# Expert results scattered to tokens instead of gathered, bank drain one expert later, and the slot cell's matmuls issued in column halves

## The diff under test

Three things are changed. The result's way back: tokens' rows are scattered with a 129th number, the row of `ys_scratch` where the result belongs; it comes back with the rows and becomes the index `yidx`, by which GpSimd scatters the results, in nine pieces, while later experts run. Unused slots hold an index outside the tokens' rows, and the token rows of `ys_scratch` are filled with zeros, during the slot attention. At the end four plain loads bring the results. Then the banks: `RESULTS` gives the pieces, and VectorE takes a piece out one expert later. Last, all matmuls of the cell are issued as two halves of the weight columns. The 2176-column zero tile made at the start, and the store of it, are gone.

```diff
+ROW = D + 1
+RESULTS = (4, 8, 12, 16, 20, 24, 28, 30, 32)
@@ sync, slot attention
             for g in range(GROUPS):
+                if g:
+                    sp.wait_ge(z_pad, 2)
+                    rows = xe_dram[0:SLOTS, :].rearrange("(p n) d -> p n d", p=128)
+                    sp.dma_start(rows[:, :, 0:D], zero.unsqueeze(1).to_broadcast([128, ST, D])).then_inc(st_zero, 16)
+                    sp.dma_start(rows[:, :, D:ROW], nowhere.unsqueeze(2), allow_slow_non_contiguous=True).then_inc(st_zero, 16)
+                    sp.dma_start(ys_dram[0:TOP1 * T, :].rearrange("(p n) d -> p n d", p=128),
+                                 zero.unsqueeze(1).to_broadcast([128, TOP1 * NT, D])).then_inc(st_zero, 16)
@@ sync, end
-            for c in range(YC):
-                sp.wait_ge(yt_ev, c + 1)
-                j0, j1 = 4 * c, min(4 * c + 4, ST)
-                sp.dma_start(ys_dram[j0 * 128:j1 * 128, :].rearrange("(n p) d -> p n d", p=128), ysr[:, j0:j1, :]).then_inc(st_ys, 16)
+            sp.wait_ge(st_ys, 16 * ST)
+            for half_, (j0, j1) in enumerate(((0, 4), (4, NT))):
+                for k in range(TOP1):
+                    r0 = k * T
+                    sp.dma_start(yg[:, k, j0:j1, :], ys_dram[r0 + j0 * 128:r0 + j1 * 128, :].rearrange("(n p) d -> p n d", p=128)).then_inc(ld_yg[half_], 16)
@@ gpsimd, start
-            gp.memset(zero, 0.0).then_inc(const, 1)
-            gp.dma_start(xe_dram[0:SLOTS, :].rearrange("(p n) d -> p (n d)", p=128), zero).then_inc(st_zero, 16)
@@ gpsimd, end
-            gp.wait_ge(st_ys, 16 * YC)
-            for j in range(NT):
-                for k in range(TOP1):
-                    gp.indirect_dma_start(yg[:, k, j * 128:(j + 1) * 128], None, ys_dram,
-                                          bass.IndirectOffsetOnAxis(ap=gidx[:, k, j:j + 1].bitcast(U32), axis=0)).then_inc(ld_yg[j // 2], 16)
+            gp.wait_ge(y_row, 2)
+            for g in range(len(RESULTS)):
+                gp.wait_ge(yt_ev, g + 1)
+                for j in range(*slot_tiles(g)):
+                    gp.indirect_dma_start(ys_dram, bass.IndirectOffsetOnAxis(ap=yidx[:, j:j + 1].bitcast(U32), axis=0),
+                                          ysr[:, j, :], None).then_inc(st_ys, 16)
@@ vector, experts
+            for part in range(2):
+                v.wait_ge(ld_xe[part], 16)
+            v.tensor_copy(yidx[:, :], xe[:, :, D]).then_inc(y_row, 1)
...
-                if e % 4 == 3:
-                    g = e // 4
-                    v.wait_ge(ye_mm, e + 1)
-                    v.tensor_tensor(ysT[:, 4 * g * CAP:4 * (g + 1) * CAP].rearrange("p (c n) -> p c n", c=4),
+                if e - 1 in RESULTS:
+                    results(RESULTS.index(e - 1))
+            results(len(RESULTS) - 1)
@@ tensor, the cell
+            def by_columns(out, w, x, start=True, stop=True, **more):
+                for r0, r1 in ((0, COL), (COL, w.shape[1])):
+                    mm = pe.matmul(out[r0:r1], w[:, r0:r1], x, start=start, stop=stop, **more)
+                return mm
...
-                pe.matmul(ps[:, 1, 0:QS], UnN, pair_rows, start=True, stop=True)
+                by_columns(ps[:, 1, 0:QS], UnN, pair_rows)
...
-                pe.matmul(ps[:QS, bank, 0:256], slots_x[:, p, :],
-                          GI[:, :, :].rearrange("p a d -> p (a d)"), start=True, stop=True).then_inc(q_proj, 1)
+                by_columns(ps[:, bank, 0:256], slots_x[:, p, :], GI[:, :, :].rearrange("p a d -> p (a d)")).then_inc(q_proj, 1)
```

More of the change, by code:

```diff
@@ L172, in build_program @@
         posk = sb("posk", [128, TOP1, NT])
-        gidx = sb("gidx", [128, TOP1, NT], I32)
+        yidx = sb("yidx", [128, ST], I32)
         sidx = sb("sidx", [128, TOP1, NT], I32)
@@ L176, in build_program @@
         trash = sb("trash", [128, TOP1, NT])
-        hT = [sb(f"hT{k}", [128, FC * CAP + WIDE - CAP]) for k in range(2)] + [xln[:, 0:FC * CAP + WIDE - CAP]]
+        hT = [sb(f"hT{k}", [128, FC * CAP + WIDE - CAP]) for k in range(2)] + [xT[:, 0:FC * CAP + WIDE - CAP]]
         hx1 = sb("hx1", [128, FC, CAP])
@@ L199, in build_program @@
         msq = [msq2[:, k * CC * 128:(k + 1) * CC * 128] for k in range(2)]
-        zero = msq2[:, 0:SLOTS]
         padd6 = carve(CC // 2 * 128)
@@ L256, in build_program @@
         slot_sq = carve(2 * 128, "work").rearrange("p (a d) -> p a d", a=2)
+        zero = carve(D, "work")
+        nowhere = carve(ST, "work")
         late_w = region[:, :].rearrange("p (e c) -> p e c", c=2 * F1)
-        xtok = folded[:, 0:T].rearrange("p (n d) -> p n d", n=NT)
-        rtok = folded[:, T:2 * T].rearrange("p (n d) -> p n d", n=NT)
-        ysr = folded[:, 2 * T:2 * T + SLOTS].rearrange("p (n d) -> p n d", n=ST)
+        xrow = folded[:, 0:TOP1 * NT * ROW].rearrange("p (k n d) -> p k n d", k=TOP1, n=NT)
+        ysr = folded[:, TOP1 * NT * ROW:TOP1 * NT * ROW + SLOTS].rearrange("p (n d) -> p n d", n=ST)
+        rtok = xln[:, :].rearrange("p (n d) -> p n d", n=NT)
         xeT = ln_tiles[:, 0:SLOTS + WIDE - CAP]
         hx = [ln_tiles[:, SLOTS + WIDE - CAP:SLOTS + WIDE - CAP + FC * CAP].rearrange("p (c n) -> p c n", c=FC), hx1[:, :, :],
-              xln[:, FC * CAP + WIDE - CAP:2 * FC * CAP + WIDE - CAP].rearrange("p (c n) -> p c n", c=FC)]
+              xT[:, FC * CAP + WIDE - CAP:2 * FC * CAP + WIDE - CAP].rearrange("p (c n) -> p c n", c=FC)]
         used["work"] = 0
-        xe = carve(SLOTS, "work").rearrange("p (n d) -> p n d", n=ST)
+        xe = carve(ST * ROW, "work").rearrange("p (n d) -> p n d", n=ST)
         ysT = carve(SLOTS, "work")
@@ L270, in build_program @@
         ohb = carve(NT * E1 // 2, "work").bitcast(BF16).rearrange("p (n e) -> p n e", n=NT)
-        yg = early_w[:, 0:2, 0:T]
+        yg = early_w[:, 0:TOP1, 0:T].rearrange("p k (n d) -> p k n d", n=NT)
         ps = ctx.enter_context(nc.psum_tensor("ps", [128, 8, 512], F32))
@@ L290, in build_program @@
         st_ys = sem("st_ys")
-        ld_yg = [sem(f"ld_yg{j}") for j in range((NT + 1) // 2)]
+        ld_yg = [sem(f"ld_yg{j}") for j in range(2)]
         st_out = sem("st_out")
@@ L367, in build_program @@
         a_pad = sem("a_pad")
+        z_pad = sem("z_pad")
         key_col = sem("key_col")
@@ L404, in build_program @@
         slot_ok = sem("slot_ok")
+        y_row = sem("y_row")
         tok_mm = sem("tok_mm")
@@ L477, in pair, with slot_tiles @@
             return slice((g * TWO + p) * QS, (g * TWO + p + 1) * QS)
-        def slot_rows_after(c):
-            return (min((c + 1) * 512, SLOTS) - 1) // (4 * CAP) * 4 + 3
+        def slot_tiles(g):
+            return (RESULTS[g - 1] * CAP // 128 if g else 0), RESULTS[g] * CAP // 128
         def expert_rows_after(c):
@@ L559, in _ @@
                 sp.dma_start(xe[:, j0:j1, :], xe_dram[j0 * 128:j1 * 128, :].rearrange("(n p) d -> p n d", p=128)).then_inc(ld_xe[part], 16)
-            for c in range(YC):
-                sp.wait_ge(yt_ev, c + 1)
-                j0, j1 = 4 * c, min(4 * c + 4, ST)
-                sp.dma_start(ys_dram[j0 * 128:j1 * 128, :].rearrange("(n p) d -> p n d", p=128), ysr[:, j0:j1, :]).then_inc(st_ys, 16)
+            sp.wait_ge(st_ys, 16 * ST)
[3 more added lines that the diff above has]
+                    sp.dma_start(yg[:, k, j0:j1, :], ys_dram[r0 + j0 * 128:r0 + j1 * 128, :].rearrange("(n p) d -> p n d", p=128)).then_inc(ld_yg[half_], 16)
             for j0, j1 in ((0, 4), (4, NT)):
                 sp.wait_ge(out_s, 2 * j1)
-                sp.dma_start(t["out"].rearrange("(n p) d -> p n d", p=128)[:, j0:j1, :], xtok[:, j0:j1, :]).then_inc(st_out, 16)
+                sp.dma_start(t["out"].rearrange("(n p) d -> p n d", p=128)[:, j0:j1, :], rtok[:, j0:j1, :]).then_inc(st_out, 16)
             sp.wait_ge(st_out, 32)
@@ L661, in _ @@
             gp.memset(A_all, 0.0).then_inc(a_pad, 1)
+            gp.memset(zero, 0.0).then_inc(z_pad, 1)
+            gp.iota(nowhere, pattern=[[1, ST]], base=TOP1 * T, channel_multiplier=ST,
+                    allow_small_or_imprecise_dtypes=True).then_inc(z_pad, 1)
             gp.wait_ge(rk_sd, 1)
@@ L716, in _ @@
             gp.memset(xeT[:, SLOTS:], 0.0).then_inc(wide_ok, 1)
-            gp.wait_ge(tok_mm, 2)
+            gp.wait_ge(tok_mm, 4)
             for k in range(DEEP):
                 gp.memset(hT[k][:, FC * CAP:], 0.0).then_inc(wide_ok, 1)
-            gp.wait_ge(slot_ok, 2)
+            gp.tensor_scalar(xrow[:, :, :, D], trash[:, :, :], float(-TRASH), None, ALU.add).then_inc(y_row, 1)
+            gp.wait_ge(y_row, 1)
+            gp.wait_ge(st_zero, 48)
             gp.wait_ge(tok_ev, 4)
+            gp.wait_ge(slot_ok, 1)
             for k in range(TOP1):
@@ L725, in _ @@
                     gp.indirect_dma_start(xe_dram, bass.IndirectOffsetOnAxis(ap=sidx[:, k, j:j + 1].bitcast(U32), axis=0),
-                                          xtok[:, j, :], None).then_inc(st_xe, 16)
-            gp.wait_ge(st_ys, 16 * YC)
-            for j in range(NT):
-                for k in range(TOP1):
```

(93 more changed lines are left out.)

1 line of the change is left out of this document (removed).

## The computation

```python
for _ in range(3):
    q_proj = rmsnorm(slots, slot_norm_w) @ Wq.T
    scores = einsum('bkd,bmd->bkm', q_proj, k_proj) * SCALE
    attn = softmax(scores, axis=-2)
    attn = attn / (sum(attn, axis=-1, keepdims=True) + EPS)
    slots = gru_cell(einsum('bkm,bmd->bkd', attn, v_proj), slots, ...)
...
top_w, top_i = top_k(softmax(xt @ gate_w + gate_b), 2)
w = top_w / sum(top_w)
pos = place of the token among those of its expert;  valid = pos < C      # C = 68
xe = zeros((32, C, D)).at[flat_e, pos_d].add(x_rep, mode='drop')
ye = gelu(xe @ w1 + b1) @ w2 + b2                                          # per expert
y = sum_k ye[flat_e, min(pos, C - 1)] * valid * w
```

## Where the time went without the edit

| what | value |
|---|---|
| median of the timed runs | 652.84 us |
| profiled execution, its own time | 654.67 us |
| span of the profile | 652.9 us |
| PE (TensorE) busy | 513.2 us, 79%, 5784 matmul records |
| DVE (VectorE) busy | 380.6 us, 58% |
| ACT (ScalarE) busy | 326.9 us, 50% |
| POOL (GpSimd) busy | 220.9 us, 34% |
| mean granted TensorE clock | 0.903 of full |
| 14 scatters of token rows (POOL, L725), in the chain | 545.61 to 561.95 us |
| chain's load of the scattered rows | 564.52 us, 4.08 us long |
| last expert's last result matmul ends | 625.66 us |
| last VectorE sum starts | 650.07 us |

### Profiler output for the unedited kernel

One profiled execution on the slowest core, in us unless ns is written; L12 is line 12 of the kernel. 1 busy time (PEld: TensorE's weight loads), 2 busy tenths in 40 slices (PEclk: granted clock), 3 DMA queues, 4 the chain that ended last, 5 costly groups with the idle time before them and its releaser, 6 DMA issues.

```text
span 652.9 us, 16640 instructions
## 1 busy us (share of the span) xinstructions
PE 513.2 (79%) x5784; PEld 387.2 (59%) x5784; DVE 380.6 (58%) x1148; ACT 326.9 (50%) x953; POOL 220.9 (34%) x410
## 2 busy tenths in 40 slices
PE   3877877787887996999999998999999570198930
PEld 2622234454743544888888887888888440188820
DVE  0589845566345444778787887778787543022212
ACT  2565834444121213887878786878778230033210
POOL 8285722225100001344444444343444104300025
PEclk9998979999757998999999999999999865599975
DMA  9995643443099926000000999300000593300112
GB/s 287 236 232 144 165 157 101 115 115 93 13 253 228 207 53 257 3 2 3 3 0 8 256 226 201 71 2 3 0 0 2 217 429 154 98 3 18 35 38 68
DMA packets 46843, 73.39 MB, mean 112 GB/s; under 512 B 4613, under 2 KB 40374, under 8 KB 45638
## 3 DMA queue, kind: packets, MB, share of 16 engines
q1 hardware_dynamic: 42588, 59.93, 36.5%
q0 software_dynamic: 1472, 8.72, 3.7%
q10 hardware_dynamic: 2730, 4.03, 2.0%
HBM read 69.06 MB, written 3.60 MB: 111 GB/s over the span
## 4 chain that ended last, share of the span: by engine, by line
PE 48%; DVE 19%; ACT 12%; issue 6%; DMA 6%; POOL 6%; ACTq 1%; POOLq 1%; DVEq 0%; SPq 0%
PE ps L1546 9%; ACT work L838 7%; PE ps L1560 5%; PE ps L1483 4%; PE ps L1686 3%; PE ps L1673 3%; PE ps L1517 2%; DVE ps L1169 2%; DMA region<-in_ctx_blk 2%; POOL xe_scratch L725 2%; PE ps L1591 2%; DVE sumsq L963 2%; PE ps L1363 2%; POOL early_w L730 2%; PE ps L1391 2%
## 5 line engine op out<-in xcount | busy, mean ns | idle before, releaser
L838 ACT ACTIVATE work<-ps,nb,rkey 125x56 f32<-125x56 f32 x576 | 176.6, 406 | 52.1 <-DVE nb L1172 49.8
L1546 PE MATMUL ps<-work,region 128*64 128x96 f32 (+1 forms) x2304 | 116.6, 252 | 7.4 <-ACT work L838 3.4
L1546 PEld LDWEIGHTS ps<-work,region 128*64 128x64 f32 (+1 forms) x2304 | 99.6, 137 | 19.0 <-ACT work L838 9.2
L1560 PE MATMUL ps<-region,work 125*64 125x129 f32 x1152 | 72.5, 273 | 4.3 <-POOL work L690 3.1
L690 POOL TENSOR_TENSOR work<-work,rs 125x336 f32<-125x336 f32 x96 | 72.1, 751 | 7.5
L1560 PEld LDWEIGHTS ps<-region,work 125*64 125x64 f32 x1152 | 64.1, 136 | 5.1 <-POOL work L690 3.6
L688 POOL TENSOR_TENSOR rs<-rs,rkey 125x6 f32<-125x6 f32 x96 | 19.4, 202 | 124.0 <-DVE rs L1184 124.0
L1169 DVE TENSOR_REDUCE ps<-ps 125x6 f32<-125x336 f32 x96 | 49.0, 510 | 19.4 <-PE ps L1546 19.0
L1180 DVE TENSOR_REDUCE sm<-work 125x6 f32<-125x336 f32 x96 | 47.4, 494 | 1.2 <-ACT work L838 0.6
L730 POOL DMA_INDIRECT early_w<-ys_scratch,gidx x14 | 13.3, 952 | 71.0 <-DMA ys_scratch<-folded 67.1
L1391 PE MATMUL ps<-xln,folded 128*128 128x448 f32 x64 | 29.9, 592 | 9.3 <-ACT region L765 9.3
(11 more groups left out here) (303 smaller groups left out, 1022.2 us busy)
## 6 DMA issues: line engine op xcount, KB each, us to landing
region<-in_w SPq DMA_DIRECT2D x6, 2048.0 KB, 18.0
region<-in_ctxT SPq DMA_DIRECT2D x16, 750.0 KB
early_w<-in_ctx SPq DMA_DIRECT2D x16, 672.0 KB
region<-in_ctx SPq DMA_DIRECT2D x16, 672.0 KB
work<-in_ctxT_blk SPq DMA_DIRECT2D x22, 187.5 KB
early_w<-in_w POOLq DMA_DIRECT2D x1, 4096.0 KB, 13.0
region<-in_ctx_blk ACTq DMA_DIRECT2D x11, 187.5 KB
early_w<-in_ctx_blk ACTq DMA_DIRECT2D x10, 187.5 KB
```

The lines of the kernel that those rows point to most:

```text
L838: i = act.activation(shares_of(p, a, h)[:, c, :], ps[:CP, 2 + 2 * a + h, c * S:(c + 1) * S], ACT.Exp, bias=nb[:, a, q:q + 1], scale=rkey[: ...
L1546: mm = pe.matmul(ps[r0:r1, 2 + 2 * a + h, c * S:c * S + WIDE], keysT[:, s, c0 + r0:c0 + r1], qT[:, p, a * S:a * S + WIDE], start=True, sto ...
L1560: mm = pe.matmul(ps[i * COL:(i + 1) * COL, bank, 0:KW], A[:CP, p % 2, i, h, c * S:c * S + COL], keys[:, 2 * p + i, h * CH + c, :], start=( ...
```

## Expected

The prediction took TensorE to bound the slot attention; 652.8 less 13 (slot attention), 5.5 (experts), 10.4 (end) and 1.9 (start) gave 622 us, 8 times in 10 between 611 and 634.

## Timing with the edit

Run time went down by 3.1%.

The kernel after took 633.3 us in the median of four runs (631.12 to 642.83) against 652.87 us for the kernel before; the ratio is 0.9692, with a 95% interval of 0.9632 to 0.9752. The slow execution of 642.83 us is left out of the ratio. So the change makes the kernel about 3% faster on the first chip and 2.4% on the other, less than the 4.7% that were forecast.

The account below looks back on a forecast made before the run.

Parts of the forecast that it names:

- In the slot attention TensorE bounds the kernel: Slot attention: a visit of about 10.5 us holds about 10.3 us of matmuls, so halving the cell's matmuls saves 13 us.
- 17 us: Slot attention: 0.7 us a visit over 24 visits, before key loads and the ScalarE and VectorE chain leave 13 us.
- A batch of whole matmuls among half-wide ones pays for the turn: Slot cell: the first whole matmuls after half-wide ones take 0.63 us instead of 0.45 us, 0.18 us for the turn.
- The rival: Slot cell: halves do not run beside each other, adding 2.2 us a visit, 53 us, so 688 us; chance of slower 0.04.
- The drain of the banks holds up the experts: Experts: TensorE idles 0.77 us and restarts slower after every fourth expert; seven times 7 us, 5.5 us after transposes.
- transposes that come in more and smaller pieces: Experts: four more visits of transposes cost about 1.5 us of the gain from the drain.
- At the end two scatters stand where 14 gathers stood: End of kernel: only two scatters are left after the last copy, ending at 640 us instead of 650.4, 10.4 us saved.
- the forecast's terms: End, after the last copy: two scatters 2.5 us, landing 2.3 us, loads about 3.5 us, seven sums 4.6 us.
- The start: Start of kernel: a 1.85 us fill lies in the chain and goes, counted as 1.9 us.

## Review

### Why the prediction was right in direction and too large

The forecast was 622 us (611 to 634), from four gains: 13 us in the slot attention, 5.5 us in the experts, 10.4 us at the end, 1.9 us at the start. Measured were 633.3 us, just inside the range. Nearly the whole difference is one step.

- **"In the slot attention TensorE bounds the kernel", so halves bring 13 us: wrong.** The slot attention's stretch got 0.34 us shorter in the profile (266.96 to 266.62 us). The saving of TensorE's own time was real and even larger than forecast (67.0 to 60.1 us busy in a 70 us window, 1 us a visit instead of 0.7), but nine visits took 94.2 us for 94.3, 10.47 us each, and TensorE's wait ahead of the scores grew from 0.3 to 0.7 us to 1.5 to 1.9 us. The visit is set by VectorE's instructions in their program order, with a turn through ScalarE and GpSimd: between 321 and 343 us the chain of waits after holds no matmul. With the matmuls whole again and all else as changed, the ratio to the kernel before was 0.9706 against 0.9692, and the visit 10.46 us. With two VectorE instructions (0.77 us) left out the visit fell to 9.79 us with halves and 10.11 us with whole matmuls: only then, with TensorE nearly all of the chain where the matmuls were whole, were halves worth something: 8.0 us in the timed medians, 4.0 us of slot attention in the profiles. I had read from 10.3 us of matmuls in a visit of 10.5 that TensorE was the bound. The profile before gives 10.0 us (67.03 us busy in 70 us), so TensorE was idle for more than 0.4 us a visit, not 0.2, and 0.3 to 0.7 us of it stood ahead of the scores: the sign that another way through the engines already set the pace. Of 17 us I had let that way and the loads of keys take 4; nearly all of it was lost.
- **A batch of whole matmuls among half-wide ones pays for the turn: right, for TensorE's own time.** Two whole matmuls took 0.63 us after half-wide ones and 0.45 us in the middle of a batch. The Trainium skill, "TensorEngine Tiling (Array Packing)", Key Properties, says that changing the tiling mode drains TensorE. The trace agrees with it, with 0.18 us more for the batch that comes first. The rival, that each half costs what a whole matmul does and the kernel takes 688 us, fell: TensorE's busy time went down by 25 us. (It spoke of eight more matmuls a visit; 432 records more over 24 visits are nine.)
- **The drain of the banks holds up the experts, 5.5 us net: right.** The experts' stretch lost 6.0 us, of which 0.8 us came from an earlier rise of the clock (3.69 to 2.87 us for the first 48 records). With each piece taken out at once again, and all else as changed, the kernel took 647.8 us, ratio 0.9828, 9 us more than the 0.9692 of the whole change; with the late drain as the only edit to the kernel before the ratio was 0.9842, and its stretch lost 7.0 us, to 48.5 us. The whole change took 49.5 us there even with the earlier clock, so some 1.7 us are lost again, which fits the transposes that come in more and smaller pieces (forecast: 1.5 us).
- **At the end two scatters stand where 14 gathers stood, 10.4 us: right.** The stretch behind the last transposes fell from 26.7 to 15.6 us, 11.1 us, and to 15.4 to 16.3 us in the five other profiles with the scatter. With the late drain as the only edit it stayed at 26.7 us. From the last copy to the last sum it is 12.2 us where the forecast's terms add up to 12.9: scatters and their landing took 3.8 us for 4.8, the loads 3.8 us for 3.5. In the timed runs of another chip less of it arrived: the kernel after was 4.5 us faster there than the one with the late drain alone (5.4 by the ratios), and the cause of the missing 5 us is open.
- **The start, 1.9 us: the mechanism is right, its worth at the end not shown.** The first layer norm begins 1.88 us earlier (7.16 for 9.04 us). A wait that I had overlooked also went: ScalarE had stood 2.07 us for the store of the zeros before its first squares. The stretch up to the slot attention was 4.3 us shorter in this pair of profiles, but it also differed by 5.4 us between two profiles of the same code on two chips.
- **Routing, taken as unchanged: 2.0 us longer.** 1.45 us of it is the routing's logits matmuls at a granted clock of 0.50 (1.2 GHz), where it had risen to 2.4 GHz before: 3.21 us for 1.76. The kernel before with only the drain edited also had 3.21 us there, so it does not come from the change.

Together: the missing 12.7 us of the slot attention and 2.0 us of routing, less 2.4 us at the start, 0.5 in the experts and 0.7 at the end, are, to 0.1 us, the 11.1 us between the 622 us forecast and the 633.1 us span. That the time still fell inside the range, by 0.7 us, is partly luck: the start gave 2.4 us more than forecast, in a stretch that varies by 5 us.

The main cause of the measured gain of 19.6 us is thus outside the cell: results scattered while experts still run, 11.1 us at the end in the profile, and results taken out of their banks one expert later, 7.0 and 8.5 us in the profiles of the two edits and 9 to 10 us by their timed ratios. The matmuls in halves brought nothing that the timed runs could measure, and about 1 us in the last three visits of the profiles.

### What to carry to other kernels

A busy share of 96% does not make an engine the bound: look whether it ever waits for the same engine in each round of the loop, however short the wait, and work out the visit along the other engines' program order before pricing a saving. The Trainium skill, "Perfetto Trace Analysis", Identifying the Most-Contended Engine, says to find the bottleneck by occupancy and to optimize that engine first, while it warns that the share of matmuls is a poor measure for TensorE; here TensorE was the busiest engine (96% by matmuls and 86% by weight loads, VectorE 79%), 7 of its 67 us in a 70 us window were taken away, and the time stayed, so the measurement decides against going by occupancy in this loop. The chain of waits is no safe guide either where two ways are almost equally long: before the change it ran through TensorE, after it through VectorE, and the visit was the same. An instruction of an in-order engine that waits for a late result belongs behind the work that others already wait for; and an indirect transfer that can start per piece should not be kept for the end.

### What the runs showed of the hardware

- Ten column halves (one matmul with 256 and four with 112 columns moving, L1559 x20) took 1.20 us in the chain of the kernel with two VectorE instructions less, where the five whole ones took 1.49 us (x10). About 0.2 us of the difference is the turn from half-wide to whole weights (0.63 against 0.45 us in the profile before); the matmuls themselves cost no more in halves.
- With two VectorE instructions left out, the change of groups, where the second group's keys are loaded, became the longest stall: four visits took 46.2 us where four undisturbed ones would take 39.2 us, and the windows put the DMA share above 1 there (1.10 to 1.17 between 360 and 410 us in the kernel before).
- The same code took 248.7 or 254.1 us for its first part in profiles on two chips, so differences of a few us ahead of the slot attention need several executions.
- The store of 2176 single numbers, one to each row of `xe_scratch`, kept SyncE's queue for 9.4 to 10.4 us; the store of the 128 numbers in each of these rows ahead of it took 0.63 us to issue.
